# Layer 0's cross attention with six context buffers and some contexts turned by TensorE, values of the self-attentions as one product per half, and the bias table built later

**Profiler page.** The page is one execution under the profiler, slowest core; times in us unless marked ns, Lnnn a source line. Parts: engine busy times, 40 slices in busy tenths (PEclk is TensorE's granted clock), DMA queues, the critical chain, the costliest instruction groups (busy, mean ns, idle before and its releaser), DMA issues.

```text
span 1305.8 us, 29423 instructions
## 1 busy us (share of the span) xinstructions
PE 1174.5 (90%) x10141; PEld 852.2 (65%) x10141; DVE 692.9 (53%) x2019; ACT 611.8 (47%) x1286; POOL 379.9 (29%) x551
## 2 busy tenths in 40 slices
PE   5786999999999799899998367899999999999798
PEld 2343665688787565688875155577777767888575
DVE  2267445555555453677774253534333346777653
ACT  2153223434333543577774232434343436777654
POOL 2014300221121024255550060123140504555450
PEclk8597999999999988999999759999999999999979
DMA  9610012122222000355430301011112110111000
GB/s 286 171 65 1 25 36 66 40 53 51 59 52 55 2 2 29 119 150 154 141 106 1 42 9 43 13 49 50 60 49 61 49 53 22 33 29 35 23 4 17
DMA packets 71018, 75.23 MB, mean 58 GB/s; under 512 B 6288, under 2 KB 63712, under 8 KB 70552
## 3 DMA queue, kind: packets, MB, share of 16 engines
q1 hardware_dynamic: 67880, 66.18, 18.7%
q0 software_dynamic: 1152, 6.97, 1.5%
q10 hardware_dynamic: 1904, 0.98, 0.5%
HBM read 71.49 MB, written 0.52 MB: 55 GB/s over the span
## 4 chain that ended last, share of the span: by engine, by line
PE 78%; DVE 6%; ACT 5%; DMA 5%; issue 2%; POOL 1%; ACTq 1%; SPq 1%; DVEq 0%; POOLq 0%
PE PS L503 13%; PE PS L515 13%; PE PS L1037 9%; PE PS L740 4%; PE PS L1047 4%; PE PS L704 4%; DMA CTX<-in_ctxT 3%; PE PS L747 2%; PE PS L506 2%; PE PS L691 2%; PE PS L823 2%; PE PS L1020 2%; PE PS L1067 2%; PE PS L1027 2%; ACT AR L1204 1%
## 5 line engine op out<-in xcount | busy, mean ns | idle before, releaser
L515 PEld LDWEIGHTS PS<-WB,AR 128*128 128x128 f32 x1568 | 189.2, 192 | 43.1 <-issue 38.6
L515 PE MATMUL PS<-WB,AR 128*128 128x128 f32 x1568 | 189.6, 275 | 0.0
L1204 ACT ACTIVATE AR<-PS,WB 128x512 f32<-128x512 f32 x160 | 110.0, 687 | 151.6 <-PE PS L503 145.5
L1037 PE MATMUL PS<-AR 128*128 128x257 f32 x512 | 138.5, 393 | 2.7 <-POOL AR L2516 2.7
L1775 DVE SCALAR_TENSOR_TENSOR ACC<-PS,SM,ACC 128x128 f32<-128x128 f32 x192 | 54.0, 344 | 95.6 <-PE PS L515 94.6
L1037 PEld LDWEIGHTS PS<-AR 128*128 128x128 f32 x512 | 87.1, 190 | 22.6 <-issue 8.4
L1650 DVE TENSOR_TENSOR AR<-PS,AR 128x512 f32<-128x512 f32 (+2 forms) x71 | 49.7, 701 | 97.4 <-ACT AR L1204 39.8
L503 PE MATMUL PS<-ZT,WB 128*128 128x512 f32 x208 | 101.3, 610 | 0.0
L503 PE MATMUL PS<-XNT,WB 128*128 128x512 f32 x168 | 87.5, 627 | 4.9 <-DVE AR L1650 3.4
L1204 ACT ACTIVATE AR<-PS 128x512 f32<-128x512 f32 (+2 forms) x82 | 43.5, 530 | 103.3 <-PE PS L506 76.6
L1204 ACT ACTIVATE AR<-PS,SM 128x257 f32<-128x257 f32 x136 | 64.6, 475 | 41.6 <-DVE SM L1858 32.0
(11 more groups left out here) (295 smaller groups left out, 2227.8 us busy)
## 6 DMA issues: line engine op xcount, KB each, us to landing
WB<-in_units SPq DMA_DIRECT2D x49, 385.0 KB, 3.1
CTX<-in_fside SPq DMA_DIRECT2D x32, 514.0 KB, 4.0
CTX<-in_ctxT SPq DMA_DIRECT2D x96, 130.0 KB, 2.1
CTX<-in_ctxT SPq DMA_DIRECT2D x8, 520.0 KB, 5.2
CTX<-in_ctxN SPq DMA_DIRECT2D x16, 258.0 KB
CTX<-in_ctxN SPq DMA_DIRECT2D x32, 129.0 KB, 2.3
AR<-in_ctxN SPq DMA_DIRECT2D x32, 64.5 KB, 3.0
AR<-in_l1x_w POOLq DMA_DIRECT2D x1, 2048.0 KB, 9.8
```

The lines of the kernel that those rows point to most:

```text
L515: m = pe.matmul(PS[:, 4 + hh, 128 * t:128 * t + 128], f_h[hh][:, c, 128 * t:128 * t + 128], WB[:, q, 2 * UNIT + 128 * c:2 * UNIT + 128 * c ...
L1037: m = pe.matmul(PS[:, 2 + g, 0:KEYS], x_qb[q][:, P * g:P * g + P], x_k[q], start=True, stop=True)
L1204: return act.activation(o, i, fn, **k)
```

**Starting point.**

- median of 3 runs: 1305.49 us (1302.21 to 1307.1)
- profiled execution, its own time: 1307.56 us
- its span in the trace: 1305.8 us
- mean granted TensorE clock: 0.937
- busy: PE / DVE / ACT / POOL: 1174.5 / 692.9 / 611.8 / 379.9 us
- moved by DMA in the first four slices of 32.6 us: 286, 171, 65, 1 GB/s
- granted clock in the same slices, in tenths: 8, 5, 9, 7
- chain that ended last: PE 78%, DVE 6%, ACT 5%, DMA 5%, issue 2%
- transfers of `ctxT` for layer 0 on that chain: 3% of the span

**Reference program.**

```python
# layer 0, cross attention: one head over 128 features; K, V = context (32, 257, 128), Q = layernorm(x)
q = Q @ Wq.T + bq ; k = K @ Wk.T ; v = V @ Wv.T + bv
out = softmax(q @ k.T / sqrt(128)) @ v @ Wo.T + bo      # per batch: 32 queries x 257 keys

# self-attentions of layers 1, 2 and 3: 16 heads of 8 features
# layer 1: within a batch of 32 tokens, causal, 4 key/value heads; layer 3: within a batch, no mask
# layer 2: attention over pairs, with a bias by relative position added to the weights:
buckets = _relative_position_bucket(rel_pos)
att_out = (softmax(q k.T) + rel_bias[buckets]) @ v
```

**Change tried.** Layer 0's cross attention is unrolled. It has six buffers for the contexts instead of two. The contexts of the first four steps are loaded as rows only, and TensorE turns them into columns (`l0_turn_context`, 8 transposes per step), copied out by ScalarE and VectorE; the last key of each context comes from a small broadcast load and is added by VectorE in place of a third product. The rows are loaded as pairs of consecutive rows per partition, in one transfer. Scores, turned weights and values have two PSUM banks each, so that scores run two steps ahead, and the end of the stage goes by halves. GpSimd starts the loads of the layers' weights, of the row vectors and of the mask only when the rows of step 6 have landed; the copying of the queries by GpSimd is gone.

In the self-attentions of layers 1, 2 and 3 the values come from one product of 512 columns per half, with weights reordered once (`VW`), and VectorE's transpose puts them in place of ScalarE's copy. The keys of the first half of the tokens are spread by ScalarE and VectorE together, and scores go by pairs of head groups. GpSimd builds layer 2's bias table (`pair_bias_table`) after layer 1's self-attention instead of after layer 0's.

```diff
+        VW = sb("VW", [P, 3, P])
...
-        l0_cT = [CTX[:, q, 0:4 * KPAD].rearrange("p (j k) -> p j k", j=4) for q in range(2)]
-        l0_cn = [CTX[:, q, 1040:1040 + 8 * FQ].rearrange("p (j c f) -> p j c f", j=4, c=2) for q in range(2)]
-        l0_cl = [CTX[0:1, q, 2072:2072 + 4 * FQ].rearrange("p (j f) -> p j f", j=4) for q in range(2)]
+        l0_size = 4 * KPAD + 8 * FQ
+        l0_at = lambda s: CTX[:, s % 6, 0:l0_size] if s % 6 < 2 else ar(7172 + l0_size * (s % 6 - 2), l0_size)
+        L0_TURNED = 4
+        l0_cT = [l0_at(s)[:, 0:4 * KPAD].rearrange("p (j k) -> p j k", j=4) for s in range(L0X_STEPS)]
+        l0_cn = [l0_at(s)[:, 4 * KPAD:l0_size].rearrange("p (j c f) -> p j c f", j=4, c=2) for s in range(L0X_STEPS)]
         l0_qp = ar(0, TOK)
         l0_qt = ar(TOK, TOK)
-        l0_qs = [ar(2048 + 128 * q, 128) for q in range(2)]
-        l0_p = [ar(2304 + KEYS * q, KEYS) for q in range(2)]
-        l0_pt = [ar(2820 + 384 * q, 384).rearrange("p (c n) -> p c n", c=3) for q in range(2)]
+        l0_p = [ar(2048 + KEYS * k, KEYS) for k in range(4)]
+        l0_pt = [ar(3076 + 256 * q, 256).rearrange("p (c n) -> p c n", c=2) for q in range(2)]
         l0_ut = ar(3588, TOK)
         l0_ct = ar(4612, TOK)
-        l0_u = ar(5636, TOK)
-        l0_neg = [SM[:, 0 + q:1 + q] for q in range(2)]
-        l0_sum = [SM[:, 2 + q:3 + q] for q in range(2)]
+        l0_u = ar(5636, TOK).rearrange("p (t n) -> p t n", t=NT)
+        l0_last = ACC
+        l0_neg = [SM[:, k:k + 1] for k in range(4)]
+        l0_sum = [SM[:, 4 + k:5 + k] for k in range(4)]
...
-            def l0_load(s, q):
-                first = isinstance(s, int) and s < 2
-                if not first:
-                    sp.wait_ge(sig["l0s_scores"], seen.up("l0s_scores"))
-                src = ctxT[bass.ds(s * 4, 4), :, :].rearrange("j p k -> p j k")
-                sp.dma_start(l0_cT[q], src).then_inc(sig[f"ctx_landed{q}"], 16)
-                if not first:
-                    sp.wait_ge(sig["l0s_u"], seen.up("l0s_u"))
-                d = sig[f"ctx_rows_landed{q}"]
-                for c in range(2):
-                    src = ctxN[bass.ds(s * 4, 4), c * P:(c + 1) * P, :].rearrange("j p f -> p j f")
-                    sp.dma_start(l0_cn[q][:, :, c, :], src).then_inc(d, 16)
-                src = ctxN[bass.ds(s * 4, 4), 2 * P:KEYS, :].rearrange("j p f -> p j f")
-                sp.dma_start(l0_cl[q], src).then_inc(d, 16)
-            seen.paired(L0X_STEPS, {"l0s_scores": 2, "l0s_u": 2}, l0_load)
-            seen.up("l0s_u", 2)
+            def l0_load(s):
+                if s >= 6:
+                    sp.wait_ge(sig["l0s_u"], s - 5)
+                if s >= L0_TURNED:
+                    src = ctxT[4 * s:4 * s + 4, :, :].rearrange("j p k -> p j k")
+                    sp.dma_start(l0_cT[s], src).then_inc(sig[f"l0_keys_landed{s - L0_TURNED}"], 16)
+                src = ctxN[4 * s:4 * s + 4, 0:2 * P, :].rearrange("j (p c) f -> p j (c f)", c=2)
+                sp.dma_start(l0_cn[s].rearrange("p j c f -> p j (c f)"), src)                    .then_inc(sig[f"l0_rows_landed{s % 6}"], 16)
+            for s in range(L0X_STEPS):
+                l0_load(s)
+            sp.wait_ge(sig["w_l0"], 16)
...
+            def l0_turn_context(s):
+
+                pe.wait_ge(sig[f"l0_rows_landed{s}"], 16)
+                if s:
+                    pe.wait_ge(sig["l0c_taken_a"], s)
+                    pe.wait_ge(sig["l0c_taken_d"], s)
+                for j in range(4):
+                    for c in range(2):
+                        m = pe.transpose(PS[:, 6 + j // 2, 256 * (j % 2) + P * c:256 * (j % 2) + P * c + P],
+                                         l0_cn[s][:, j, c, 0:P], ident)
+                    if j % 2:
+                        m.then_inc(sig["l0c_turned"], 1)
+            pe.wait_ge(sig["last_taken"], 1)
+            l0_turn_context(0)
             turn(XN)
-            wide(2, w("l0x_q"), XNT, True).then_inc(sig["lin_ready"], 1)
+            for hh in range(2):
+                half_taken(hh)
+                pe.matmul(bank(2 + hh), w("l0x_q"), XNT[:, 512 * hh:512 * hh + 512], start=True, stop=True)\
+                    .then_inc(sig["lin_ready"], 1)
+            l0_turn_context(1)
+            for hh, name in enumerate(("lin_taken", "lin_taken_d")):
+                pe.wait_ge(sig[name], seen.up(name))
+                pe.matmul(bank(4 + hh), w("l0x_k"), l0_qt[:, 512 * hh:512 * hh + 512], start=True, stop=True)\
+                    .then_inc(sig["lin_ready"], 1)
+
+            def l0_scores(s):
...
+            def l0_values(s):
+                pe.wait_ge(sig["l0s_pt_taken"], s + 1)
+                if s >= 2:
+                    pe.wait_ge(sig["l0s_u_taken"], s - 1)
+                pe.wait_ge(sig[f"l0_rows_landed{s % 6}"], 16 * (s // 6) + 16)
+                for c in range(2):
+                    for j in range(4):
+                        m = pe.matmul(PS[32 * j:32 * j + 32, 4 + s % 2, 0:P], l0_pt[s % 2][:, c, 32 * j:32 * j + 32],
+                                      l0_cn[s][:, j, c, 0:P], start=(c == 0), stop=(c == 1), skip_group_check=True)
+                m.then_inc(sig["l0s_u"], 1)
+
...
+            l0_scores(0)
+            l0_turn_context(2)
+            l0_scores(1)
+            for s in range(L0X_STEPS):
+                l0_turn(s)
+                if s == 0:
+                    l0_turn_context(3)
+                if s + 2 < L0X_STEPS:
+                    l0_scores(s + 2)
+                if s == 1:
+                    pe.wait_ge(sig["lin_taken_d"], seen.up("lin_taken_d"))
+                if s == 7:
+                    l0_value_weights(0)
+                l0_values(s)
+                if s == 5:
+                    l0_turn_values(0)
             pe.wait_ge(sig["bias_ready"], 1)
-            carry(X)
-            wide(4, w("l0x_v"), l0_ut, True).then_inc(sig["lin_ready"], 1)
-            pe.wait_ge(sig["lin_taken"], seen.up("lin_taken"))
-            project(l0_ct, w("l0x_o"))
+            carry_half(0, X)
+            l0_turn_values(1)
+            l0_project(0)
+            l0_value_weights(1)
+            carry_half(1, X)
+            l0_project(1)
...
-            def c_scores(half, query, causal):
-
-                out = lambda b, g: PS[32 * b:32 * b + 32, 4 * half + g, :]
-
-                def hide(g):
+            def taken(*names):
+                for name in names:
+                    pe.wait_ge(sig[name], seen.up(name))
+
+            def c_out_at(half, b, g):
+                return PS[32 * b:32 * b + 32, 4 * half + g, :]
+
+            def c_hide(half, groups):
+
+                for g in groups:
                     r = slice(32 * g, 32 * g + 32)
                     for b in range(4):
-                        pe.matmul(out(b, g).rearrange("p (m k) -> p m k", k=32), ident[r, r],
+                        pe.matmul(c_out_at(half, b, g).rearrange("p (m k) -> p m k", k=32), ident[r, r],
                                   w("causal")[r].unsqueeze(1).broadcast_to([32, 16, 32]), start=True, stop=False,
                                   skip_group_check=True)
-                if causal and half == 0:
-                    for g in range(HG):
-                        hide(g)
-                for name in ("ck_taken", "cq_taken", "cq_taken_d"):
-                    if half in kq_waits[name]:
-                        pe.wait_ge(sig[name], seen.up(name))
-                for g in range(HG):
-                    r = slice(32 * g, 32 * g + 32)
-                    if half and g >= 2:
-                        pe.wait_ge(sig["cv_taken"], seen.up("cv_taken"))
-                    if causal and half:
-                        hide(g)
-                    for tt in range(4):
-                        for b in range(4):
+
+            def c_scores(half, groups, query, causal=False):
+
+                for tt in range(4):
+                    for b in range(4):
+                        for g in groups:
+                            r = slice(32 * g, 32 * g + 32)
                             n = 16 * half + 4 * tt + b
-                            m = pe.matmul(out(b, g)[:, P * tt:P * tt + P], query(n)[r], c_kb[r, P * n:P * n + P],
-                                          start=not causal, stop=True, skip_group_check=True)
-                    m.then_inc(sig["c_scores"], 1)
-
-            def c_values(half, source, weight):
-
-                by_head = weight.rearrange("p (g h d) -> p h g d", g=HG, h=4)
-                for i in range(16):
-                    for h in range(4):
-                        m = pe.matmul(PS[32 * h:32 * h + 32, 6 + half, 32 * i:32 * i + 32]
-                                      .rearrange("p (g d) -> p g d", g=HG),
-                                      source(16 * half + i), by_head[:, h], start=True, stop=True,
-                                      skip_group_check=True)
-                m.then_inc(sig["cv_ready"], 1)
```

(289 more changed lines are left out.)

195 lines of the change are left out of this document (76 added, 119 removed).

**Outcome.** The edit saved 2.7% of the run time.

The changed kernel takes 1270.26 us (median of 4, 1265.03 to 1274.61) against 1306.3 us in the same comparison (median of 4): ratio 0.9729, 95% interval 0.9693 to 0.9766. It is faster, by 36 us in the medians and by 35.5 us in the two traced spans (1305.8 and 1270.3 us). The mean granted TensorE clock went from 0.937 to 0.958.

A forecast was written before the change was run, and what follows sets the result against it. The prediction took waits for context transfers in layer 0's cross attention to bound the kernel there. It summed 24 + 7 - 2 = 29 us, perhaps 2 us more from the clock, to 1275 us, between 1263 and 1288.

The forecast's parts named there:

- the stage is bound by transfers while TensorE idles at half clock: Layer 0's cross attention: the kernel waits for transfers, mostly column contexts; TensorE needs little, its clock down to half.
- The gain of 24 us: Layer 0's cross attention: last projection near 43 us instead of 67.17 us, 24 us gained, all on the chain.
- The last contexts: Layer 0's cross attention: with about 5 MB held back, some 7.5 MB at 286 GB/s land near 30 us.
- The 2 us for a clock that falls less: Early in the kernel: perhaps 2 us more gained from a TensorE clock that falls less.
- The self-attentions: Three self-attentions: one value product per half and earlier scores save 2 to 3 us in each, together 7 us.
- The bias table: After layer 1's self-attention: table takes about 27 us, expert biases come behind it; 2 us charged as loss.
- The strongest way to a slower kernel: Held-back weights land after layer 0's cross attention, losing the 24 us; table delays expert biases over 10 us; 1314 us; slower: 0.03.
- the terms of the cross attention and the clock: Layer 0's cross attention, 24 us gained, and a clock that falls less early on, perhaps 2 us.

**Why the prediction was right.**

**What made the kernel faster.** The main cause is layer 0's cross attention, which no longer waits for one transfer per step. With that part of the change alone the kernel took 1279.05 us against 1306.09 us (ratio 0.9809, 0.9753 to 0.9865), which is 27.0 of the 36 us. In the trace of the whole change the scores of successive steps start about 2 us apart, (30.81 - 17.14) / 7, in place of 4.7 us, (52.75 - 19.87) / 7, and the last projection starts at 40.84 us in place of 67.17 us. The new self-attentions bring most of the rest: with the table in its old place the kernel took 1271.45 us with them and 1279.05 us without.

**Which part of it.** Two things were tried apart: the new code with six buffers, and the loads of weights held back.

| start of the last projection, us | weights at once | weights held back |
|---|---|---|
| two buffers, code as before | 67.17 | 68.37 |
| six buffers, new code, four steps turned | 50.43 | 40.84 |

With two buffers, holding back until the last contexts had landed wins 3.0 us at the last step's scores (49.70 us instead of 52.75 us; 4.4 us from step to step instead of 4.7 us), and the edit lost that again, since an addition on GpSimd stood behind the issued loads. The transfer of a step's columns begins only when a step has ended, and on the chain of waits it still took 3.7 to 6.4 us with the queues empty, where it took 3.9 to 5.0 us beside the weights. With six buffers the loads run ahead, and then holding back the 4.3 MB is worth 9.6 us, all at the stage's start: TensorE gets the first context at 9 us and not at 19 us. So the new code comes first and the held weights add to it; with two buffers the latter bring nothing that these runs resolve. Turning by TensorE is the smallest part: with all contexts loaded as columns, the last projection starts at 43.31 us, 2.5 us later, and the kernel takes 1275.69 us (1272.66 to 1283.59, against 1265.03 to 1274.61 with four steps turned). The new code has more in it than the buffers: scores run two steps ahead, the third product of each step is gone, GpSimd no longer copies queries, and the end goes by halves. No run takes these from the buffers, so what the buffers alone are worth is not shown.

The Trainium skill, "DMA: Bandwidth & Descriptors", section "Issuing engines are not separate DMA queues", says that transfers from all issuing engines run on the same 16 DMA engines and interleave. The traces agree: loads issued by GpSimd delayed contexts issued by SyncE, by 10 us at the start and, where they were issued around one step's contexts, from about 4 us to 17.89 us.

**The steps of the prediction.**

- That the stage is bound by transfers while TensorE idles at half clock, and that its last projection would start near 43 us instead of 67.17 us, held: it was 40.84 us. The gain of 24 us was 26.3 us, and 27.6 us by the first turn of the next stage.
- The last contexts were forecast to land near 30 us, as 7.5 MB at 286 GB/s, and landed at 30.76 us. This agreement is partly luck. The DMA engines did not work through: the last transfer was issued only at 24.03 us, when the values of step 1 had freed its buffer, and from 21.0 to 22.5 us the DMA engines moved 13 GB/s. What was held back were 4.3 MB, not about 5.
- The 2 us for a clock that falls less: the stage behind, from its first turn to that of its output, took 32.55 us instead of 34.24 us, 1.7 us. Its query, key and value products took 7.03 us instead of 8.73 us, with a granted clock of 1.00 from 40 to 60 us. But both kernels with two buffers and held weights also took 32.55 us there, though they idled in the stage ahead as the kernel before did. So that the removed waits won these 1.7 us is not shown.
- The self-attentions were to bring 7 us, 2 to 3 each. The sum is right, 7.6 us with the table in its old place, and its distribution is not. Layer 3's took 37.9 to 38.2 us from turn to turn in the four traces with the new one and 43.3 to 46.3 us in the four with the old one, so it alone brings 5 us or more. Layer 2's pair attention took 87.8 to 90.0 us new and 89.4 to 91.5 us old; the two overlap, so its gain of 1 or 2 us is not resolved. Layer 1's, with the table out of its way, took 44.6 us; the old one took 44.6 to 46.3 us. There TensorE waits 0.77 and 2.16 us for ScalarE and then runs masks and scores at half clock (granted clock 0.50 from 429 to 439 us).
- The bias table was charged with 2 us because the expert biases would come behind it. This step failed in its mechanism. The expert biases never waited for the table, which had ended 2.98 us earlier; they waited for VectorE. What the table costs comes by way of VectorE: GpSimd's operations stretch VectorE's small operations wherever the two meet. In the old place this is in layer 0's feed-forward, which took 119.2 to 121.5 us in the five traces with the table there and 115.9 to 116.1 us in the three with it moved (4.8 us between the two that differ in nothing else). In the new place it is in layer 1. The norm behind the self-attention ends 1.8 us later, since TensorE's first turn of the feed-forward waits 2.81 us instead of 1.01 us. The feed-forward took 56.5 us in all three traces with the table moved, 51.5 us in the one that differs in the table alone, and 49.6 to 54.3 us in the other four with the table in the old place: the expert biases start 24.5 us behind its first turn instead of 21.8 us, and TensorE, having waited 5.52 us instead of 1.84 us, does its next four products in 3.78 us instead of 1.98 us. With the table put back alone the kernel took 1271.45 us against 1270.26 us: the move as a whole is worth nothing that these runs resolve.
- The strongest way to a slower kernel, weights that land too late, did not come: they were issued from 29.97 us on, and the stage that needs them starts at 46 us. Its 1314 us do not follow from its terms either: with the 24 us lost, the 7 us kept and 10 us of delay it would be 1308.5 us.

The prediction of 1275 us was 5 us high. 3.3 us of that are the terms of the cross attention and the clock (29.3 us instead of 26). The rest agrees by luck more than by its terms. Where it had no term, 5.4 us were won in layer 0's feed-forward, 1.6 us in layer 1's cross attention and 3.7 us in layer 2, and 9.9 us were lost in layer 1's self-attention and feed-forward. Of these 9.9 us, 3.0 came before the table began, in a self-attention whose granted clock was 0.83 in its first 10 us where it was 1.00 with the table put back. Another trace with the moved table lacks them, and their cause stays open.

**What to carry to other kernels.**

Where each step waits for its own transfer, look at what starts the transfer. If it is the end of a step, let the loads run ahead first, with more buffers; here it paid to clear the queues of loads that are needed later only then. When loads are held back, let them start behind the last urgent transfer, not just before it, and keep work that the chain needs from standing behind their issue on the same engine. Ahead of moving work to an idle GpSimd, check whether VectorE has a chain of small operations there: what is off the path on GpSimd can lie on VectorE's.

**What the runs showed of the hardware.**

- **GpSimd work stops some VectorE operations until it ends.** With the bias table beside layer 0's gates a copy of 128x64 from SBUF to SBUF took 1.41 us instead of 0.20 us and a TENSOR_SCALAR 2.15 instead of 0.19 us; with the table moved, a SCALAR_TENSOR_TENSOR of 128x4 in layer 1's norm took 1.96 instead of 0.16 us. Each ended within 0.1 us of the GpSimd operation beside it. A TENSOR_TENSOR of 128x512 took 1.82 instead of 0.69 us, a TENSOR_REDUCE kept its 0.69 us.

```profile
449.98 1.96 DVE L1750 SCALAR_TENSOR_TENSOR SD<-MV,SD 128x4 f32<-128x4 f32 x1
```

```profile
449.61 2.32 POOL L2560 TENSOR_TENSOR ACC<-W,ACCB 128x1024 f32<-128x1024 f32 x1
```

  These rows are of the changed kernel, VectorE and GpSimd: 449.98 + 1.96 = 451.94 us and 449.61 + 2.32 = 451.93 us. The Trainium skill, "SBUF — State Buffer", section "Who interferes with whom", says that copies and TENSOR_SCALAR can enter two-port modes, in which VectorE and GpSimd shut each other out for a whole instruction, that operations with two SBUF inputs contend with GpSimd instructions that read SBUF, and that a reduction on trn2 never contends. The traces agree: the copy and the TENSOR_SCALAR lasted until GpSimd's operation was over, the two operations with two SBUF inputs got longer, and the reduction did not.
- **Large loads issued around a small urgent one can hold it up for nearly their whole time.** In the kernel with two buffers, 4.3 MB of weights that GpSimd issued from 2.3 us before to 1.6 us behind the last 520 KB of column contexts made their 4 us 17.89 us, although SyncE had issued these.
- **Idle time can cost twice.** In the kernel before, TensorE waited up to 2.5 us in each step of layer 0's cross attention, the granted clock was 0.50 from 30 to 60 us, and eight score products took 1.08 us; in the changed kernel, at 1.00, they take 0.64 us. In layer 1's feed-forward a wait of 5.52 us was followed by four products in 3.78 us, one of 1.84 us by the same products in 1.98 us. The clock does not follow from the waits just ahead in every case: the query, key and value products behind the cross attention took 7.03 us also in a kernel whose cross attention had idled as before.
